# Layer 0 attention: maximum tiles in a ring of three PSUM banks, between single score products

### Which function is being tuned?

```python
def _L0_conv_ref(x, qkv_w, qkv_b, proj_w, proj_b, rel_pos_h, rel_pos_w):
    ...
    attn = jnp.einsum('bqd,bkd->bqk', q * scale, k)
    ...
    attn = attn + rel_h[..., :, None] + rel_w[..., None, :]
    attn = attn.reshape(B * NUM_HEADS, hw, hw)
    attn = jax.nn.softmax(attn, axis=-1)
    out = jnp.einsum('bqk,bkd->bqd', attn, v)
```

### What was edited?

Bank 4 and 5 and the sums' bank 7 become one ring of three. The maximum tiles, the rows and the sums of all halves but the last take the next bank of the ring in the order in which PE makes them, and each waits for the reader of what stood three places before it. PE's order in a unit becomes: the two score products of one head, one tile, for each of the four heads; then the product with V, the sums (in unit 1), and the fifth and sixth tile. The tiles of a half stay in units 0 to 5 (5, 5, 6, 5, 5 and 6 of them). On DVE the tiles of a unit, and the merge in unit 5, now stand ahead of the unit's add. Layer 1 keeps its order.

```diff
+        ring = [("rows", 0, 0)]
+        for hb in range(BLOCKS):
+            for v in range(PER_HALF):
+                tiles = [("max",) + piece for piece in maxima_in(hb, v)]
+                rows = [("rows", hb + 1, 0)] if v == ROWS_AT[0] and hb + 1 < BLOCKS else []
+                totals = [("sums", hb - 1, 0)] if v == 1 and hb else []
+                ring += tiles[0:1] + tiles[1:2] + rows + tiles[2:4] + totals + tiles[4:]
+        RING = [4, 5, 7]
...
                     for v in range(U[layer] // HALF):
                         if layer == 0:
+                            for ahead, i in maxima_in(hb, v):
+                                maxima(ahead, [i])
+                                if i == pieces(ahead) - 1:
+                                    merge(ahead)
                             accumulate(hb, v)
+                            if hb > first_block:
+                                for cut in CUTS_AT.get(v, []):
+                                    reciprocals(hb - 1, CUTS[0], [cut])
+                            continue
...
+                def bank_free(item):
+
+                    kind, hb, i = ring_before(item) or ("none", 0, 0)
+                    if kind == "max":
+                        pe.wait_ge(max_done, max_before(hb) + i + 1)
+                    if kind == "rows":
+                        pe.wait_ge(nmax_act, 2 * (hb + 1))
+                    if kind == "sums":
+                        pe.wait_ge(sums_copied, hb + 1)
...
+                    elif layer == 0:
+                        bank_free(("max", hb, i))
...
-                    for j in range(2):
+                    for j in some:
                         g = 2 * pair + j
...
+                def full_unit(c, u):
...
+                    for pair in range(2):
+                        for j in range(2):
+                            if after[0] < KC:
+                                scores(*after, pair, (j,))
+                            tile(2 * pair + j)
+                        if pair == 0 and v == ROWS_AT[0] and hb + 1 < BLOCKS:
+                            maxima_rows(hb + 1)
+                    weighted(c, u)
+                    if v == 1 and hb:
+                        totals(hb - 1)
+                    for n in range(4, len(some)):
+                        tile(n)
```

More of the change, by code:

```diff
@@ L485, in pieces_at @@
         def pieces_at(hb, v):
[L489 to L492, removed]
+            return range(PIECES_TO[v], PIECES_TO[v + 1])
         def exp_tile(layer, c, u):
@@ L508, in build, with maxima_in, ring_bank, sums_bank @@
         PER_HALF1 = U[1] // HALF
+        def maxima_in(hb, v):
+            ahead, n = hb + 1, TILE_UNITS[0]
+            if ahead >= BLOCKS or v >= n:
+                return []
+            return [(ahead, i) for i in range(pieces(ahead) * v // n, pieces(ahead) * (v + 1) // n)]
+        ring = [("rows", 0, 0)]
[6 more added lines that the diff above has]
+        RING = [4, 5, 7]
+        ring_at = {item: n for n, item in enumerate(ring)}
+        def ring_bank(item):
+            return RING[ring_at[item] % len(RING)]
+        def sums_bank(hb):
+            return ring_bank(("sums", hb, 0)) if hb < BLOCKS - 1 else 7
+        def ring_before(item):
+            return ring[ring_at[item] - len(RING)] if ring_at[item] >= len(RING) else None
         def adds_of(hb):
@@ L539, in normalised_before, with inverted_before @@
             return (BLOCKS - 1 + TAIL_CUTS) * (hb // BLOCKS) + hb % BLOCKS
+        CUTS_AT = {6: [0]}
+        CUTS = [len(CUTS_AT), 1]
+        def inverted_before(hb):
+            return ((BLOCKS - 1) * CUTS[0] + TAIL_CUTS) * (hb // BLOCKS) + hb % BLOCKS * CUTS[hb // BLOCKS]
         EARLY_TILES = (NT // HALF - 1) * G
@@ L555, in piece_place @@
             if hb < BLOCKS:
-                return i // HALF, i % HALF * BANK, (i % HALF + 1) * BANK, 4 + i % 2
+                return i // HALF, i % HALF * BANK, (i % HALF + 1) * BANK, ring_bank(("max", hb, i))
             return i, 0, T, 4 + i % 2
@@ L926, in normalise @@
                     for i in range(cuts):
-                        pool.wait_ge(inverted, normalised_before(hb) + i + 1)
+                        parts = CUTS[layer] if cuts == 1 else 1
+                        pool.wait_ge(inverted, inverted_before(hb) + parts * (i + 1))
                         at_half = hb % HALF * BANK + i * n
@@ L1163, in copy_rows @@
                             act.wait_ge(b_in[c % 2], placed(B_DMAS, layer, c))
-                    rows = 1 if layer == 0 else D
+                    rows, bank = (1, ring_bank(("rows", hb, 0))) if layer == 0 else (D, 4)
                     for g in (2 * pair, 2 * pair + 1)[:2 - layer]:
                         last = act.activation(QB[layer][c % 2][D:D + rows, g, half * BANK:(half + 1) * BANK],
-                                              PS[D * g:D * g + rows, 4, :], ACT.Copy)
+                                              PS[D * g:D * g + rows, bank, :], ACT.Copy)
                     last.then_inc(nmax_act, 1)
@@ L1214, in copy_sums @@
                     buffers_free(hb)
-                    act.activation(norm_buffers(hb)[0][:, :], PS[:, 7, :], ACT.Copy).then_inc(sums_copied, 1)
+                    act.activation(norm_buffers(hb)[0][:, :], PS[:, sums_bank(hb), :], ACT.Copy).then_inc(sums_copied, 1)
                 act.activation(warm[:, :], ones[:, 0:1], ACT.Exp)
@@ L1381, in maxima @@
                         dve.wait_ge(max_psum, max_before(hb) + i + 1)
+                        if 1 < hb < BLOCKS and i < HALF:
+                            dve.wait_ge(max_merged, hb - 1)
                         if hb == 0:
@@ L1396, in merge, with reciprocals @@
                     dve.tensor_tensor(dst, nmax_part[:, 0], nmax_part[:, 1], ALU.min).then_inc(max_merged, 1)
-                def reciprocals(hb, cuts):
+                def reciprocals(hb, cuts, some):
                     dve.wait_ge(sums_copied, hb + 1)
                     n, sums = BANK // cuts, norm_buffers(hb)[0]
-                    for i in range(cuts):
+                    for i in some:
                         dve.reciprocal(sums[:, i * n:(i + 1) * n], sums[:, i * n:(i + 1) * n]).then_inc(inverted, 1)
@@ L1440, in _ @@
                         if layer == 0:
+                            for ahead, i in maxima_in(hb, v):
+                                maxima(ahead, [i])
+                                if i == pieces(ahead) - 1:
+                                    merge(ahead)
                             accumulate(hb, v)
+                            if hb > first_block:
+                                for cut in CUTS_AT.get(v, []):
+                                    reciprocals(hb - 1, CUTS[0], [cut])
+                            continue
                         if hb + 1 < end_block:
                             maxima(hb + 1, pieces_at(hb + 1, v))
-                            if layer == 0 and v == TILE_UNITS[0] - 1:
-                                merge(hb + 1)
-                            if layer and v == ROWS_AT[1]:
+                            if v == ROWS_AT[1]:
                                 copy_rows(hb + 1)
-                        if v == ROWS_AT[layer] and hb > first_block:
-                            reciprocals(hb - 1, 1)
-                reciprocals(end_block - 1, TAIL_CUTS)
+                        if v == ROWS_AT[1] and hb > first_block:
+                            reciprocals(hb - 1, 1, range(1))
+                reciprocals(end_block - 1, TAIL_CUTS, range(TAIL_CUTS))
                 m = moes[layer]
@@ L1777, in max_piece @@
                             pe.wait_ge(nmax_act, 2 * hb)
-                            if layer:
-                                pe.wait_ge(nmax_dve, 2 * (hb - BLOCKS))
+                            pe.wait_ge(nmax_dve, 2 * (hb - BLOCKS))
                         pe.wait_ge(max_done, number if i == 0 else number - 1)
@@ L1793, in maxima_rows @@
                         pe.wait_ge(max_done, max_before(hb + 1))
+                    bank = 4
+                    if layer == 0:
+                        bank_free(("rows", hb, 0))
+                        bank = ring_bank(("rows", hb, 0))
                     for n in range(NT // HALF):
@@ L1796, in maxima_rows @@
                             c, column = hb // HALF % KC, NT * g + hb % HALF * (NT // HALF) + n
-                            last = pe.matmul(PS[D * g:D * g + D, 4, n * P:(n + 1) * P],
+                            last = pe.matmul(PS[D * g:D * g + D, bank, n * P:(n + 1) * P],
                                              nmax[:, c, column:column + 1].broadcast_to([P, D]), ident[:, :],
@@ L1800, in maxima_rows, with scores @@
                     last.then_inc(nmax_psum, 1)
-                def scores(c, u, pair):
+                def scores(c, u, pair, some=(0, 1)):
                     half, kt, lo, hi = units(layer)[u]
                     use = 2 * (PV_BEFORE[layer] + U[layer] * c + u) + pair
-                    if u % (U[layer] // 2) == 0:
```

(45 more changed lines are left out.)

### What does the profiler show before the change?

One profiled execution on the slowest core, in us unless ns is written; L12 is line 12 of the kernel. 1 busy time (PEld: TensorE's weight loads), 2 busy tenths in 40 slices (PEclk: granted clock), 3 DMA queues, 4 the chain that ended last, 5 costly groups with the idle time before them and its releaser, 6 DMA issues.

```text
span 1063.0 us, 14309 instructions
## 1 busy us (share of the span) xinstructions
PE 983.2 (92%) x4756; PEld 637.0 (60%) x4757; DVE 544.9 (51%) x945; ACT 322.9 (30%) x482; POOL 510.8 (48%) x375
## 2 busy tenths in 40 slices
PE   6998999999998899999598989879898999999998
PEld 3755454555455666666446656458676777777764
DVE  4466677888766455555466677783121222222224
ACT  2524545545542122222324545151111111111100
POOL 5614767776660122221443667565577766700014
PEclk9999999999999999999899999979998999999999
DMA  8679607100027375511336200503867777731015
GB/s 314 159 199 332 155 1 165 34 1 1 2 90 261 104 265 189 196 59 45 103 106 153 60 2 1 222 1 119 304 239 261 258 252 266 252 118 45 15 48 153
DMA packets 52492, 147.42 MB, mean 139 GB/s; under 512 B 7153, under 2 KB 26105, under 8 KB 52184
## 3 DMA queue, kind: packets, MB, share of 16 engines
q1 hardware_dynamic: 37080, 80.00, 24.5%
q0 software_dynamic: 15360, 66.73, 18.4%
HBM read 87.78 MB, written 29.03 MB: 110 GB/s over the span
## 4 chain that ended last, share of the span: by engine, by line
PE 65%; DVE 12%; POOL 10%; DMA 6%; issue 4%; ACT 3%; DVEq 0%; SPq 0%; ACTq 0%; POOLq 0%
PE PS L2017 14%; PE PS L2039 8%; POOL raw L990 6%; PE PS L1783 6%; PE PS L1834 5%; PE PS L1693 5%; PE PS L1976 5%; DMA raw<-in_Wg_r 4%; DVE nmax_part L1388 4%; PE PS L1815 3%; PE PS L1922 3%; PE PS L2065 3%; PE PS L1817 3%; POOL Wgu L988 2%; DVE exp_acc L1420 2%
## 5 line engine op out<-in xcount | busy, mean ns | idle before, releaser
L1188 ACT ACTIVATE expS<-PS 128x1024 f32<-128x1024 f32 (+3 forms) x156 | 135.5, 877 | 117.3 <-PE PS L1817 113.6
L918 POOL TENSOR_TENSOR exp_acc<-exp_acc,expS 128x512 f32<-128x512 f32 (+1 forms) x65 | 124.9, 1921 | 47.4 <-ACT expS L1188 46.4
L2039 PE MATMUL PS<-Wd,hidT 128*128 x414 | 141.3, 486 | 1.7 <-DVE hidT L1580 1.0
L1388 DVE TENSOR_REDUCE nmax_part<-PS 128x1 f32<-128x512 f32 x160 | 103.7, 684 | 44.7 <-PE PS L1783 44.0
L1815 PE MATMUL PS<-QA,KS 128*128 128x512 f32 (+3 forms) x312 | 114.4, 372 | 5.4 <-ACT QB L1166 4.8
L1783 PE MATMUL PS<-KS,QA 128*128 128x512 f32 (+2 forms) x288 | 109.7, 426 | 9.8 <-DVE nmax L1388 5.2
L1817 PE MATMUL PS<-QB,KS 128*128 128x512 f32 (+3 forms) x312 | 109.9, 358 | 0.0
L2039 PEld LDWEIGHTS PS<-Wd,hidT 128*128 128x128 f32 x414 | 77.9, 189 | 48.4 <-issue 2.7
L2017 PE MATMUL PS<-Wgu,xbT_high 128*128 x207 | 90.8, 439 | 11.1 <-DMA Wgu_low<-raw 7.5
L2017 PE MATMUL PS<-Wgu,xbT 128*128 x276 | 97.4, 490 | 1.7 <-ACT xbT L1285 1.7
L1783 PEld LDWEIGHTS PS<-KS,QA 128*128 128x128 f32 x288 | 52.0, 187 | 76.3 <-DVE nmax_part L1388 44.4
(11 more groups left out here) (195 smaller groups left out, 1611.4 us busy)
## 6 DMA issues: line engine op xcount, KB each, us to landing
Wgu_low<-raw POOLq DMA_DIRECT2D x15, 1152.0 KB, 6.0
Wgu<-in_Wgu SPq DMA_DIRECT2D x8, 1152.0 KB, 5.7
raw<-in_Wu_r POOLq DMA_DIRECT2D x8, 1152.0 KB, 7.2
Wd<-in_Wd_r POOLq DMA_DIRECT2D x8, 1152.0 KB, 9.2
raw<-in_Wg_r POOLq DMA_DIRECT2D x7, 1152.0 KB, 8.8
part_rows<-parts SPq DMA_DIRECT2D x2, 3072.0 KB, 17.6
Wd<-in_Wd SPq DMA_DIRECT2D x8, 576.0 KB, 7.7
block_rows_in<-zero_src SPq DMA_DIRECT2D x1, 4416.0 KB, 15.2
```

The lines of the kernel that those rows point to most:

```text
L918: last = pool.tensor_tensor(acc, older, exp_tile(0, c, u)[:, pair, heads], ALU.add)
L1188: act.activation(exp_tile(layer, c, unit)[:, pair, :].rearrange("p (b n) -> p b n", b=2)[:, :, lo:hi], PS[:, 2 * pair:2 * pair + 2, lo:hi] ...
L1388: dve.tensor_reduce(dst, src, axis=AX.XY if hb == 0 else AX.X, op=ALU.max, negate=True).then_inc(max_done, 1)
L2039: last = pe.matmul(PS[:, 7, 0:C], hidT[layer][:, par, i, :], Wd[layer][:, bass.ds(s, 1), i, :], start=i == 0, stop=i == m.IC - 1)
```

### What were the times without the change?

| | before |
|---|---|
| time, median of 3 | 1069.12 us (1068.67 to 1069.47) |
| span of the profiled execution | 1063.0 us |
| PE busy | 983.2 us (92%) |
| DVE busy | 544.9 us (51%) |
| ACT busy | 322.9 us (30%) |
| POOL busy | 510.8 us (48%) |

### Did it help?

New time over old: 0.9949, so faster.

| | before | after |
|---|---|---|
| time, median of 20 | 1070.45 us (1066.43 to 1072.73) | 1065.33 us (1059.28 to 1068.99) |
| ratio after to before | | 0.9949 (95%: 0.9934 to 0.9963) |
| span of the profiled execution | 1063.0 us | 1060.0 us |
| one half of the layer 0 attention, rows to rows | 38.23 us | 36.73 us |
| rows of its first half, from the start | 89.80 us | 88.61 us |

The kernel is 0.5% faster: 5.1 us in medians. "Rows to rows" is the time from the first product that turns a half's maxima into rows to that of the next half. In the trace four such periods are 1.50 us shorter each, and the one before them (half 0 to half 1) is only 0.62 us shorter, 35.34 us in place of 35.96. The rows of the last half come 7.85 us earlier; 6.66 us of that lie between the first rows and the last, and 1.19 us ahead of the first rows, where the change does not act.

The account below looks back on a forecast made before the run. DVE and PE were taken to bound each other, DVE setting the pace but waiting for tiles. About 1.8 us of a half's 5.5 us back, five times, made 9 us: 1060.0 us, between 1053 and 1067.

Parts of the forecast that it names:

- What bounds the stage: Units 0 to 5 of a half: DVE, about 4.7 us a unit against PE's 4.2, sets the pace yet waits for tiles.
- carry DVE over the product with V: Units 0 to 5 of a half: a third bank keeps DVE supplied during PE's V product; idles were up to 1.59 us.
- The size, 1.8 us a half and 9 us in all: Layer 0 attention: about 1.8 us of each half's 5.5 us of waits come back, five times, 9 us.
- units 0 and 1 together: Start of a half: both units stay bound by PE, at some 4.2 and 5.1 us.
- the other 22 tiles: Tiles of a half outside units 0 and 1: they take DVE 15.0 us, and four adds 4 to 5.5 us.
- single tiles at DVE's pace: PE's order in a unit: a head's scores and one tile take 0.71 us, just the time of a reduction.
- the add behind the merge: Unit 5 of a half: its add, moved behind the merge, saves about another 1.0 us ahead of the rows.
- The first tile of a half one head earlier: Start of a half: its first tile comes one head earlier, gaining 0.5 us.
- The price, adds that meet GpSimd: DVE's adds behind the tiles: one that met a GpSimd add took 2.67 us, not 1.02; GpSimd's work gets denser.
- The way to slower: Four adds of each half lose 0.6 us more than waits give back: 12 us against 9, 1072 us; slower: 0.10.

### Why was the prediction right in its direction and too large in its size?

The main cause of the outcome is the third PSUM bank in the ring. With the ring alone, and both engines' old orders, a half of the layer 0 attention took 36.35 us, against 38.23 us before and 36.73 us with the full change; with the new orders and only two banks it took 40.17 us, and the kernel was 1.05% slower than before.

- **What bounds the stage.** The prediction held that DVE (32 reductions and the adds) sets the pace of six of the eight units and idles because two banks run empty while PE makes the product with V. That was right: the waits for tiles fell from 5.11 to 3.45 us of a half with the change, and to 2.47 us with the bank alone. But the third bank did not carry DVE over the product with V altogether: 1.12 us of waits are left in units 2 to 5, of 2.88 us, and the prediction had put them at nothing.
- **The size, 1.8 us a half and 9 us in all.** Four of the five halves gave 1.50 us each and the first 0.62 us, 6.7 us in all between the rows of the first and of the last half, in both traces of the changed kernel. Why the first half gave less is not shown. Timed, the difference was 5.1 us in the first series and 7.5 us in a later one. So the direction and the wait that it named were right and the size too large, by 1.5 to 4 us.
- **Two errors that cancelled.** The prediction gave units 0 and 1 together 9.3 us, and DVE 15.0 us for the other 22 tiles with 4 to 5.5 us for four adds, 19.0 to 20.5 us. Measured from start to start these took 9.15 and 19.56 us, but the second came out by luck: the 22 reductions took 13.60 us, not 15.0, the adds 4.82 us, and 1.15 us of waits, the shortest counted in, were left where none were expected. In the kernel before the two parts took 9.87 and 19.90 us. So the 1.50 us of a half are 0.44 us of the first tile, 0.72 us of units 0 and 1, and only 0.34 us of units 2 to 5.
- **The step that failed: single tiles at DVE's pace.** The prediction argued that a head's scores with one tile take PE 0.71 us, "just the time of a reduction", and counted this as part of the gain. With PE's old order put back, and the ring and DVE's new order kept, the half became 0.46 us shorter, 36.27 us. With PE's old order the first tile comes 0.46 us later, but the adds take 4.43 us in place of 5.13, since they fall elsewhere in GpSimd's work, and the waits 3.22 us in place of 3.45. With DVE's old order, single tiles cost 0.77 us, and again 0.72 us of it lie in the adds. The pace was misread too. Reductions whose tiles already wait in banks start every 0.60 us (four in 2.47 us), single tiles come every 0.70 us (four in 2.77 us). So in unit 0 DVE takes each single tile as it comes and idles 0.73 us when PE turns to V; with tiles in pairs it is 0.36 us. The mean duration of 0.684 us holds an overlap with the next instruction and is not the pace of a full queue.
- **The term that was mis-sized: the add behind the merge.** It was to save about 1.0 us ahead of the rows. With the other adds ahead of their tiles, moving only that add behind the merge gave 0.31 us, 36.81 us a half in place of 37.12: the merge then met a GpSimd add and took 0.54 us, not 0.17, and DVE waited 0.73 us for the last tiles. The four adds that are left took 5.13 us, within the predicted 4 to 5.5 us, but the five of before had taken only 4.56 us.
- **The first tile of a half one head earlier.** Predicted 0.5 us, measured 0.44 us.
- **The price, adds that meet GpSimd.** The way to slower was real and smaller than the gain: the mean add rose from 1.02 to 1.22 us. The prediction set 2.67 us for an add that met a GpSimd add against 1.02 us; that is the mean of all, and one that meets nobody takes 0.68 us. These are the GpSimd adds of the changed kernel around DVE's add of 1.78 us, which starts at 228.16 us:

```profile
225.71 3.69 POOL L949 TENSOR_TENSOR exp_acc<-exp_acc,expS 128x512 f32<-128x512 f32 x2 [1.47 <-ACT expS L1220]
229.88 3.69 POOL L949 TENSOR_TENSOR exp_acc<-exp_acc,expS 128x512 f32<-128x512 f32 x2 [0.49 <-ACT expS L1220]
```

  GpSimd's pair ends at 229.40 us and DVE's add at 229.94 us, 0.54 us later, though an add that meets nobody takes 0.68 us in all: it did most of its work only when GpSimd was done. The Trainium skill, page "SBUF — State Buffer", section "SBUF: two separate sides", says that the two engines share one pair of SBUF ports, and that of a DVE operation with two SBUF inputs and a GpSimd operation that reads SBUF the one that starts first holds the pair for its whole instruction, while the other blocks. The trace agrees: that add, and the one of 1.64 us at 219.13 us, end 0.54 to 0.56 us behind a GpSimd add.

### What carries over to other kernels?

When a reader idles each time its producer turns to other work, one more buffer helps: it paid 1.9 us a half here. Spreading the deliveries evenly added nothing; it took 0.5 to 0.8 us away, mostly because the reader's other work, the adds, then met more of another engine's. So a new order is judged by what it moves as well as by what it evens out. Put the parts of a combined change back one by one; here the part that was argued best cost time. And compare the untouched stages of the two profiles, ahead of the changed one and behind it, before a gain or a loss there is ascribed to the change: one short profile of the kernel before looked like 4.8 us given back.

### What did the runs show of the hardware that was not expected?

- Queued PSUM reductions of 128x512 on DVE start every 0.60 us, though the profile lists 0.684 us for one; with single tiles in two banks they start every 0.66 us (four in 2.66 us).
- Even the merge, 16 columns wide, which takes 0.17 us, takes 0.52 to 0.54 us where it meets a GpSimd add.
- The stretch behind the attention, which the change leaves alone, took 784.3 to 792.6 us in the eight profiles, and 789.1 and 790.3 us in the two of the changed kernel. PE's waits there for the weights of the layer 1 experts vary from 7.2 to 10.3 us, but do not follow its length: they are 7.5 us in the shortest and 7.2 us in one of 790.5 us.
- The span of an execution goes with its mean granted TensorE clock. Of the 20 of the changed kernel, the five at 0.981 to 0.984 of full speed spanned 1057.1 to 1060.0 us, and the 15 at 0.974 to 0.978 spanned 1061.4 to 1066.8 us. The profile of the kernel before, with the shortest stretch behind the attention, had 0.982, the first of the changed kernel 0.981, the other six 0.974 to 0.978. In the attention itself it was 1.00 before and after (118 to 318 us). Which of the two sets the other is not shown.
